# Two-layer cross-attention block on 8 cores: second attention's value and output products with weights and moving data exchanged, and a front with its own banks for each item

**Profile.** One profiled execution on the slowest core, in us unless ns is written; L12 is line 12 of the kernel. 1 busy time (PEld: TensorE's weight loads), 2 busy tenths in 40 slices (PEclk: granted clock), 3 DMA queues, 4 the chain that ended last, 5 costly groups with the idle time before them and its releaser, 6 DMA issues.

```text
span 88.2 us, 1648 instructions; the slowest of 8 cores (86.7 to 88.2 us)
## 1 busy us (share of the span) xinstructions
PE 79.1 (90%) x599; PEld 55.0 (62%) x599; DVE 49.8 (57%) x134; ACT 39.2 (44%) x98; POOL 27.8 (32%) x63
## 2 busy tenths in 40 slices
PE   4999979869999999789788999979999999998990
PEld 1387957527888696326547475567665976694830
DVE  1110549977845464009696699967952548573450
ACT  2501003439664926813938488394606133741110
POOL 6991033350430429889960002300000410020020
PEclk9999999999999999999999999999999999999999
DMA  1979979700000000000000000000000000000011
GB/s 24 275 176 306 284 225 305 245 6 8 12 9 9 5 8 0 4 0 0 0 0 7 0 0 7 0 0 0 0 7 0 0 0 0 0 0 0 7 60 60
DMA packets 3767, 4.52 MB, mean 51 GB/s; under 512 B 1746, under 2 KB 2607, under 8 KB 3759
## 3 DMA queue, kind: packets, MB, share of 16 engines
q1 hardware_dynamic: 3471, 4.33, 17.4%
q10 hardware_dynamic: 288, 0.09, 0.6%
HBM read 4.07 MB, written 0.26 MB: 49 GB/s over the span
## 4 chain that ended last, share of the span: by engine, by line
PE 71%; DVE 16%; ACT 7%; issue 3%; ACTq 0%
DVE neg_max L551 7%; PE PS L824 7%; PE PS L775 7%; PE PS L783 6%; PE PS L934 5%; PE PS L838 5%; ACT probs L720 4%; PE PS L1051 4%; PE PS L1038 3%; PE PS L947 3%; PE PS L1070 3%; PE PS L1029 2%; PE PS L973 2%; PE PS L1083 2%; DVE probsT L567 2%
## 5 line engine op out<-in xcount | busy, mean ns | idle before, releaser
L367 POOL TENSOR_TENSOR rstd<-ve,half_neg 128x2 f32<-128x2 f32 (+1 forms) x12 | 7.9, 662 | 44.7 <-DVE ve L630 35.4
L551 DVE TENSOR_REDUCE neg_max<-PS 128x1 f32<-128x1024 f32 (+1 forms) x8 | 9.6, 1216 | 4.8 <-PE PS L934 4.8
L775 PE MATMUL PS<-warm 128*128 128x512 bf16 x30 | 10.4, 455 | 1.2 <-DVE warm L478 1.2
L720 ACT ACTIVATE probs<-PS,neg_max 128x1024 f32<-128x1024 f32 (+1 forms) x8 | 8.9, 1112 | 3.8 <-DVE neg_max L551 3.6
L483 DVE BATCH_NORM_STATS2 stats<-PS 128x6 f32<-128x256 f32 x16 | 6.1, 421 | 5.7 <-PE PS L824 4.9
L947 PE MATMUL PS<-score_rhs,probs 128*128 128x128 f32 (+1 forms) x64 | 8.2, 271 | 0.5 <-ACT probs L720 0.5
L947 PEld LDWEIGHTS PS<-score_rhs,probs 128*128 128x128 f32 (+1 forms) x64 | 6.7, 140 | 2.6 <-ACT probs L720 1.3
L775 PEld LDWEIGHTS PS<-warm 128*128 128x128 bf16 x30 | 3.4, 115 | 5.6 <-issue 2.8
L783 PE MATMUL PS<-nT,w_qkv 128*128 128x256 f32 (+1 forms) x24 | 6.8, 380 | 0.0
L729 ACT ACTIVATE probsT<-PS 128x512 f32<-128x512 f32 (+1 forms) x8 | 4.5, 563 | 4.5 <-PE PS L947 4.5
L934 PE MATMUL PS<-kT,qT 32*64 32x512 f32 (+1 forms) x44 | 5.3, 621 | 1.2 <-ACT kT L697 0.9
(11 more groups left out here) (133 smaller groups left out, 148.0 us busy)
## 6 DMA issues: line engine op xcount, KB each, us to landing
xT<-in_xT SPq DMA_DIRECT2D x4, 256.0 KB, 5.2
w_qkv<-in_w_qkv SPq DMA_DIRECT2D x1, 896.0 KB, 10.1
w_o<-in_w_o SPq DMA_DIRECT2D x1, 512.0 KB, 10.2
w_out<-in_w_out SPq DMA_DIRECT2D x1, 512.0 KB, 10.5
w<-in_w SPq DMA_DIRECT2D x1, 256.0 KB, 3.2
rows<-in_rows SPq DMA_DIRECT2D x1, 256.0 KB, 10.2
out<-res SPq DMA_DIRECT2D x2, 128.0 KB, 1.8
v_b<-in_v_b SPq DMA_DIRECT2D x1, 128.0 KB, 10.1
```

Of the source, the lines that this page charges most:

```text
L367: return pool.tensor_tensor(dst, src, half_neg[:, 0:n], ALU.pow)
L551: dve.tensor_reduce(neg_max[0:m, t:t + 1], PS[0:m, s_banks(t), :].rearrange("p b k -> p (b k)"), X_AXIS, ALU.max, negate=True).then_inc(s_ ...
L720: act.activation(probs[0:m, t % 4, :], PS[0:m, s_banks(t), :].rearrange("p b k -> p (b k)"), ACT.Exp, bias=neg_max[0:m, t:t + 1], accum_ou ...
L775: pe.matmul(PS[:, bank, :], warm[:, 0:P], warm[:, :], start=True, stop=True)
```

**Starting point.**

| | before |
|---|---|
| time, median of 3 runs | 89.82 us |
| the profiled execution's own time | 89.88 us |
| its span on the slowest core (5) | 88.2 us (all cores: 86.7 to 88.2) |
| TensorE (PE) busy | 79.1 us, 90% |
| VectorE (DVE) busy | 49.8 us, 57% |
| ScalarE (ACT) busy | 39.2 us, 44% |
| GpSimd (POOL) busy | 27.8 us, 32% |
| granted TensorE clock | full throughout |
| chain that ended last | PE 71%, DVE 16%, ACT 7%, issue 3% |

**Reference program.**

```python
x = x + attend(layernorm(x) @ W.T + b, keys=ctx, values=ctx)        # softmax over 77 rows
# 8 heads of 32 over the 1024 tokens of a batch; a segment e of 256 tokens uses
# only 256 >> e columns of its normed input and of its output
x = x + self_attention(norm(layernorm(x)), q_w, k_w, v_w, o_w) + layernorm(x)
# 16 heads of 16, keys and values from ctx, masked; each head has the same 16 x 16 weights
x = x + softmax(mask(q k^T) / 16) v @ Wo.T + bo                     # q from layernorm(x)
n = layernorm(x)
x = x + n @ weight.T + pooled(n) @ disha
```

**Change tried.**

- The product with the second attention's values has the values as the stationary operand (32 columns, two heads) and the turned probabilities as moving data, so its result comes out transposed; eight such products go to four groups of columns. Values no longer carry a column of ones: DVE sums the exponentials (`dn`), takes reciprocals and spreads them over 16 columns for each head, TensorE transposes them (`rx`), ACT copies them, and DVE multiplies (`n1`), once for each half of the heads.
- The output product (`wt`) has the weights stationary, and its result is transposed too; DVE adds the transposed centred input with the output bias (`zb`, `uT`). TensorE turns the sum back (`ff`), from where DVE takes the moments, and ACT adds the mean. The old transposes and copies of `wo` and `uT` fall away, as does Pool's addition of the bias.
- The first attention's row factors are spread by Pool (`rw`) and turned by one transpose. The centring of the last weights (`wf`) is made in the first round of the middle on TensorE, and in DVE's list between the sixth maximum and the second `at`.
- In the front each item keeps banks of its own; normed tiles, keys and queries go into them. Queries are projected once, and the second layout is copied by two DMAs from SBUF to SBUF. The energies of the second tile wait for `n1` of the first. Pool's work on the mask and on one block of keys moves between the powers of the front.

```diff
...
+GROUPS = HC // 2
+BLOCKS = [(0, 0), (1, 0), (1, 1), (2, 1), (2, 2), (3, 2), (3, 3), (4, 3)]
+BLOCK_ORDER = [0, 3, 4, 7, 1, 2, 5, 6]
...
-WQK = (HR + 1) * DH0
+WK = (HR + TURNS - 1) * DH0
...
-ORDER_PE = [("sw", 0), ("fill", 2), ("sc", 0), ("sb", 0), ("sc", 1), ("mix", 0), ("kv", 0), ("sc", 2), ("pt", 0),
-            ("x1", 0), ("fill", 4), ("fill", 1), ("fill", 1), ("pt", 1), ("fill", 1), ("x1", 1), ("nt", 0),
-            ("sc", 3), ("pt", 2), ("kp", 0), ("nt", 1), ("qp", 0), ("x1", 2), ("kp", 1), ("pt", 3), ("vp", 0),
-            ("x1", 3), ("qp", 1), ("nt", 2), ("vp", 1), ("nt", 3), ("kp", 2), ("kp", 3)]
...
...
-
-
-ORDER_POOL = [("r0", 0), ("r0", 1), ("r0", 2), ("r1", 0), ("r1", 1), ("r0", 3), ("r1", 2), ("r1", 3)]
-LOOP_PE = [("sc", 0), ("fill", 1), ("vp", 2), ("vp", 3), ("tu", 0), ("sc", 1), ("tu", 1), ("rr", 0), ("pv", 0),
-           ("tu", 2), ("sc", 2), ("fill", 1), ("tu", 3), ("rr", 1), ("op", 0), ("pv", 1), ("tu", 4), ("sc", 3),
-           ("rr", 2), ("tu", 5), ("zT", 0), ("pv", 2), ("tu", 6), ("e", 0, 0), ("tu", 7), ("rr", 3), ("e", 0, 1),
-           ("op", 1), ("pv", 3), ("tt", 0, 0), ("oz", 1), ("wf", 1), ("tp", 0, 0), ("zT", 1), ("tt", 0, 1),
-           ("e", 1, 0), ("tp", 0, 1), ("fill", 1), ("e", 1, 1), ("tt", 1, 0), ("wo", 0), ("tt", 1, 1), ("tp", 1, 0),
-           ("tp", 1, 1), ("fill", 1), ("uT", 0), ("wo", 1), ("ff", 0), ("uT", 1), ("fill", 2), ("ff", 1),
-           ("fill", 1), ("fill", 1)]
-LOOP_DVE = [("mx", 0), ("mx", 1), ("vo", 2), ("rc", 0), ("tu", 0), ("vo", 3), ("mx", 2), ("tu", 1), ("mx", 3),
-            ("rc", 1), ("at", 0), ("tu", 2), ("mx", 4), ("tu", 3), ("mx", 5), ("op", 0), ("rc", 2), ("at", 1),
-            ("tu", 4), ("mx", 6), ("tu", 5), ("mx", 7), ("tu", 6), ("rc", 3), ("at", 2), ("e", 0, 0), ("tu", 7),
-            ("e", 0, 1), ("at", 3), ("op", 1), ("e", 1, 0), ("n1", 0), ("e", 1, 1), ("wo", 0), ("wf", 0), ("n1", 1),
-            ("wo", 1), ("ff", 0), ("ff", 1)]
...
+ORDER_PE = [("fill", 1), ("sw", 0), ("sb", 0), ("sc", 0), ("fill", 1), ("mix", 0), ("sc", 1), ("kv", 0), ("sc", 2),
+            ("pt", 0), ("x1", 0), ("fill", 1), ("fill", 1), ("fill", 1), ("fill", 1), ("fill", 1), ("fill", 1),
+            ("sc", 3), ("pt", 1), ("nt", 0), ("x1", 1), ("vp", 0), ("pt", 2), ("kp", 0), ("x1", 2), ("pt", 3),
+            ("nt", 1), ("x1", 3), ("qp", 0), ("kp", 1), ("nt", 2), ("nt", 3), ("vp", 1), ("kp", 2), ("kp", 3)]
+ORDER_DVE = [("sw", 0), ("sb", 0), ("st0", 0), ("mix", 0), ("as", 0), ("st0", 1), ("pn", 0), ("st0", 2), ("as", 1),
+             ("st1", 0), ("pn", 1), ("no", 0), ("st0", 3), ("as", 2), ("st1", 1), ("pn", 2), ("as", 3), ("pn", 3),
+             ("no", 1), ("st1", 2), ("st1", 3), ("no", 2), ("vo", 0), ("no", 3), ("vo", 1)]
+ORDER_ACT = [("sw", 0), ("ex", 0), ("kv", 0), ("pt", 0), ("ex", 1), ("no", 0), ("pt", 1), ("nt", 0), ("ex", 2),
+             ("pt", 2), ("ex", 3), ("no", 1), ("pt", 3), ("kh", 0), ("nt", 1), ("no", 2), ("qh", 0), ("no", 3),
+             ("nt", 2), ("kh", 1), ("nt", 3), ("kh", 2), ("kh", 3)]
+
+
+ORDER_POOL = [("r0", 0), ("r0", 1), ("r0", 2), ("r1", 0), ("r0", 3), ("ma", 0), ("r1", 1), ("kb", 0), ("r1", 2),
+              ("r1", 3), ("gr", 0), ("wf", 0), ("kb", 1), ("rw", 0), ("rw", 1), ("xo", 0), ("lp", 0), ("rw", 2),
+              ("xo", 1), ("rw", 3), ("lp", 1)]
+LOOP_PE = [("fill", 1), ("sc", 0), ("vp", 2), ("vp", 3), ("tu", 0), ("sc", 1), ("tu", 1), ("rr", 0), ("wf", 1),
+           ("pv", 0), ("tu", 2), ("sc", 2), ("rr", 1), ("tu", 3), ("pv", 1), ("tu", 4), ("op", 0), ("sc", 3),
+           ("tu", 5), ("rr", 2), ("zT", 0), ("pv", 2), ("tu", 6), ("e", 0, 0), ("e", 0, 1), ("tu", 7), ("rr", 3),
+           ("op", 1), ("pv", 3), ("tt", 0, 0), ("oz", 1), ("tt", 0, 1), ("rx", 0, 0), ("tp", 0, 0), ("tp", 0, 1),
+           ("zT", 1), ("rx", 0, 1), ("e", 1, 0), ("e", 1, 1), ("wt", 0, 0), ("fill", 1), ("wt", 0, 1), ("tt", 1, 0),
+           ("ff", 0), ("rx", 1, 0), ("tt", 1, 1), ("tp", 1, 0), ("rx", 1, 1), ("tp", 1, 1), ("wt", 1, 0),
+           ("wt", 1, 1), ("ff", 1), ("fill", 1), ("fill", 1), ("fill", 1), ("fill", 1), ("fill", 1), ("fill", 1),
+           ("fill", 1), ("fill", 1), ("fill", 1)]
+LOOP_DVE = [("mx", 0), ("mx", 1), ("vo", 2), ("tu", 0), ("rc", 0), ("vo", 3), ("mx", 2), ("tu", 1), ("mx", 3),
+            ("rc", 1), ("at", 0), ("tu", 2), ("mx", 4), ("tu", 3), ("mx", 5), ("wf", 0), ("at", 1), ("tu", 4),
+            ("rc", 2), ("op", 0), ("mx", 6), ("tu", 5), ("mx", 7), ("at", 2), ("rc", 3), ("tu", 6), ("e", 0, 0),
+            ("tu", 7), ("e", 0, 1), ("dn", 0, 0), ("at", 3), ("oh", 1), ("dn", 0, 1), ("op", 1), ("n1", 0, 0),
+            ("n1", 0, 1), ("e", 1, 0), ("e", 1, 1), ("uT", 0), ("dn", 1, 0), ("dn", 1, 1), ("n1", 1, 0),
+            ("n1", 1, 1), ("x3", 0), ("uT", 1), ("x3", 1), ("ff", 0), ("ff", 1)]
+LOOP_ACT = [("ex", 0), ("ex", 1), ("tu", 0), ("tu", 1), ("rr", 0), ("ex", 2), ("ex", 3), ("tu", 2), ("rr", 1),
+            ("tu", 3), ("ex", 4), ("ex", 5), ("tu", 4), ("tu", 5), ("rr", 2), ("zT", 0), ("ex", 6), ("ex", 7),
+            ("tu", 6), ("zb", 0), ("tu", 7), ("rr", 3), ("e", 0, 0), ("e", 0, 1), ("tt", 0, 0), ("tt", 0, 1),
+            ("rx", 0, 0), ("zT", 1), ("rx", 0, 1), ("zb", 1), ("e", 1, 0), ("tt", 1, 0), ("e", 1, 1), ("tt", 1, 1),
+            ("rx", 1, 0), ("rx", 1, 1), ("x3", 0), ("x3", 1)]
...
-        KEY_BANK = [5, 5, 5, 2]
-        NORM_BANK = 4
-        VALUE_BANK = [3, 6, 7, 6]
+        VALUE_BANK = [0, 2, 6, 7]
         MIX_BANK = 5
-        CENTRE_BANK = 5
-        Q_BANK = 2
+        CENTRE_BANK = 7
+        TURN_BANK = 5
         FILL_BANK = 6
         PV_BANK = 6
-        TILE_BANK = [7, 4]
-        X_BANKS = [0, 2, 6, 0]
+        OUT_BANK = 7
+        X3_BANK = [4, 7]
+        FF_BANK = [5, 6]
+        X_BANKS = [0, 2, 6, 4]
...
+            sp.wait_ge(q_sb, C)
+            for turn in range(1, TURNS):
+                m = turn * DH0
+                sp.dma_start(qT[m:P, turn, :], qT[0:P - m, 0, :]).then_inc(q_turned, 16)
+                sp.dma_start(qT[0:m, turn, :], qT[P - m:P, 0, :]).then_inc(q_turned, 16)
...
+            def pair_rec_wide(u):
+
+                pool.wait_ge(rec_ready, u + 1 if u + 1 < PAIRS else PAIRS + 1)
+                pool.tensor_copy(rec0_wide[:, 2 * u:2 * u + 2], rec0[:, 2 * u:2 * u + 2].unsqueeze(2).to_broadcast([P, 2, OWN])
+                                 ).then_inc(rw_ready, 1)
...
+                if kind == "oh":
+
+                    dve.wait_ge(oh_ps, 1)
+                    dve.wait_ge(base_ready, 2 * OWN_TILES)
+                    add_out(n, 1)
+                elif kind == "op":
                     dve.wait_ge(op_ps, n + 1)
                     dve.wait_ge(base_ready, 2 * (n + 1))
-                    for half in range(2):
-                        ps, w = slice(half * OWN, (half + 1) * OWN), D >> (2 * q + half)
-                        dve.tensor_tensor(xo[ps, q, 0:w], PS[ps, bank, D:D + w], xo[ps, q, 0:w], ALU.add).then_inc(x2_ready, 1)
+                    add_out(n, 0)
+                    if n == 0:
+                        add_out(n, 1)
...
+                elif kind == "dn":
+                    i = C * n + c
+                    dve.wait_ge(p1_ready, i + 1)
+                    dve.tensor_reduce(en_sum[:, i], en[:, i], X_AXIS, ALU.add).then_inc(sum_ready, 1)
+                    dve.wait_ge(sum_ready, i + 1)
+                    dve.reciprocal(rec1[:, i], en_sum[:, i]).then_inc(r1_done, 1)
+                    dve.wait_ge(r1_done, i + 1)
+                    dve.tensor_copy(rec_wide[:, i], rec1[:, i].unsqueeze(2).to_broadcast([P, HC, DH1])).then_inc(r1_ready, 1)
+                elif kind == "tt":
+                    i = C * n + c
+                    dve.wait_ge(p1T_ps, 2 * i + 2)
+                    dve.tensor_copy(p1T[:, i, 3:ECH].rearrange("p c q -> p (c q)"), PS[:, e_banks(i), 0:2 * P][:, 1]).then_inc(p1T_dve, 1)
+                elif kind == "uT":
+
+                    dve.wait_ge(wt_ps, n + 1)
+                    dve.wait_ge(zb_sb, C * (n + 1))
+                    dve.tensor_tensor(uT[:, n].rearrange("p c q -> p (c q)"), PS[:, FF_BANK[n], 0:D],
+                                      zbT[:, n].rearrange("p c q -> p (c q)"), ALU.add).then_inc(uT_sb, 1)
                 elif kind == "n1":
-                    dve.wait_ge(o1_ps, C * (n + 1))
-                    both = PS[:, bank, 0:C * PVW].rearrange("p (c h w) -> p c h w", c=C, h=HC)
-                    dve.reciprocal(rec1[:, n], both[:, :, :, DH1]).then_inc(r1_ready, 1)
-                    dve.wait_ge(r1_ready, n + 1)
-                    dve.tensor_tensor(attn1[:, n].rearrange("p (c h d) -> p c h d", c=C, h=HC), both[:, :, :, 0:DH1],
-                                      rec1[:, n].unsqueeze(3).to_broadcast([P, C, HC, DH1]), ALU.mult).then_inc(a1_ready, 1)
+                    i = C * n + c
+                    dve.wait_ge(o1_ps, i + 1)
+                    dve.wait_ge(rx_sb, i + 1)
```

(214 more changed lines are left out.)

216 lines of the change are left out of this document (88 added, 128 removed), and 3 rows, old and new, of the table LOOP_ACT.

**Outcome.** Faster: a run takes 5.4% less time than it did.

The changed kernel takes 85.12 us (median, 84.89 to 85.14) against 89.86 us before: the ratio is 0.9462, with a 95% interval of 0.9445 to 0.9480, so 4.7 us or 5.4% less.

What follows compares the result with a forecast made beforehand. TensorE was taken to bound the late front, a TensorE, DVE and ACT chain the end. Savings of 1.1 (queries), 1.06 (centring) and 3.9 (end), 6.1 us together, minus 1.6 left 4.5: 85.3 us, range 83.6 to 87.2.

Steps and rivals of the forecast that it cites:

- The query projection that falls away: Late front on TensorE: dropping the queries' second projection saves 1.1 us; its replacement DMA hides behind several microseconds of other projections.
- The whole front: Stretch ahead of the middle: its only priced gain was the dropped query projection, 1.1 us.
- Pool's mask work: Front, on Pool: can hold up a power; in the strongest way to no gain it stalls the front by 2 us.
- The centring product: TensorE, ahead of the second tile's energies: the product leaves this stretch, which saves 1.06 us.
- Its subtraction: The centring's subtraction on DVE: moves into the middle, where DVE's maxima are on the chain, and costs 0.8 us.
- The end, from the second tile's first maximum: Chain from that maximum to the last result: summed to 10.2 us instead of 14.1, so 3.9 less.
- both sums of exponentials with their reciprocals: End, second tile, DVE: two sums with reciprocal and spreading stand on the chain with 2.4 us.
- transpose, copy and divisions: End, second tile: transpose, copy and two divisions take 0.9 us of the chain.
- The output product: End, second tile: the output product takes 0.45 us of the chain.
- Turning back: End: turning the result back takes 0.25 us of the chain.
- the value products and the two transposes with their copies: End: most of the 3.9 us gain comes from value products, 2.34 us for two before, and two transposes with copies.
- A lump of 1.6 us: Taken off the 6.1 us gain for the first tile's sums, the centring's subtraction on DVE and Pool's mask work.

**Why the prediction was right in its total, and wrong in several of its terms.**

The measured change is 4.7 us less (89.86 to 85.12); 4.5 less was forecast, with 85.3 us. Two causes make it. The front is shorter: with the old front put back in the changed kernel it took 87.36 us, 2.1 us more by the ratios. And the chain at the end is shorter, 11.20 us from the first maximum of the second own tile's energies to the last result, against 14.13 before. Between the two lie a loss of 0.93 us in the middle and as much regained.

- *The query projection that falls away was put at 1.1 us, and its DMA was said to hide.* That held: with the queries projected twice the kernel took 86.12 us, 1.0 more, and the projection stood in the chain with 1.15 us. The transfers were issued at 29.74 and 30.39 us and landed 2.3 and 2.0 us later, while the scores began at 36.15 us. The Trainium skill, "DMA: Bandwidth & Descriptors", section "Anatomy of one DMA — SWDGE (gpsimd) path", names about 2.0 us of fixed cost for a transfer on GpSimd's path; these went by SyncE's queue, and their 2.0 and 2.3 us come near it.
- *The whole front was put at those 1.1 us.* This missed. The keys that the first scores wait for were ready 2.1 us earlier, and the first maximum came 1.77 us earlier (38.07 against 39.84), since one `fill` product (its result has no use) of 0.39 us now stands ahead of the scores. About 1.1 us come from the items' own banks and the new order: by so much, by the ratios (0.958 and 0.970), the kernel with the queries projected twice is faster than the one with the whole old front. Which of the two, banks or order, was not tried.
- *Pool's mask work was feared to hold up a power of the front.* It did, and it cost nothing on the path. The mask's 2.31 us ran from 21.43 us; the second item's moments were there at 22.4 us, and its power started at 24.27. In that time the chain that ended last goes by TensorE, which worked without a wait from 21.72 to 33.98 us.
- *The centring product was to give 1.06 us at the end.* It gave 0.8: with the centring put back late the second own tile's maximum came 0.8 us later and the kernel took 85.82 us, 0.7 more.
- *Its subtraction was to cost the middle 0.8 us.* Taken by itself this is wrong. With the subtraction out of the middle, the seventh of the eight maxima in the middle stood at the same 16.73 us behind the first (15.80 before). The loss came from another move of the diff, which the prediction did not price: the output product of the first own tile went behind TensorE's fifth turning, and DVE's addition and moments (1.55 us, 53.22 to 54.77) behind the copy that waits for this turning, right ahead of the seventh maximum. With this group back in its old place and the centring late, the seventh maximum came 15.79 us after the first, and the kernel took 84.98 us instead of 85.82. But the group had filled the very gap that the subtraction now stands in. So the two moves belong together, and together they won nothing: 84.98 us without both, 85.12 with both.
- *The end, from the second tile's first maximum, was put at 10.2 us instead of 14.1.* It was 11.20, so 2.9 us were won and not 3.9. The sum went along the wrong engine. It put both sums of exponentials with their reciprocals, 2.4 us, on the path; with the reductions of 1.58 us left out, the kernel took 84.80 us, 0.3 less, and this stretch became 0.12 us shorter. The path goes over the first tile's last layer and TensorE instead:

```profile
73.09 0.42 DVE uT L654
...
73.56 0.44 PE PS L1135 x2
74.00 0.87 PE PS L1138 x4
74.86 0.23 PE PS L1107
75.09 0.55 PE PS L1084 x5
75.64 0.58 PE PS L1099 x16
76.22 0.26 PE PS L1107
76.48 0.58 PE PS L1099 x16
77.05 1.14 PE PS L1123 x8
...
78.21 0.44 DVE uT L654
...
78.69 0.44 PE PS L1135 x2
79.13 0.87 PE PS L1138 x4
```

These are pieces of the chain that ended last in the changed kernel (start us, us, what). From 73.56 us the first tile's turning back and last product (L1135, L1138), the factors' transpose (L1107), the second tile's turning (L1084), two value products (L1099) and the output product (L1123) follow each other on TensorE without a wait, up to 78.19. That is 4.6 us, where the sum had 3.75 (2.4 for the sums, 0.9 for transpose, copy and divisions, 0.45 for the output product). It had none of the 1.3 us of the first tile's last layer. The last exponential ended at 74.58 us, ahead of the second tile's turning at 75.09, so it is not on the path. The output product was estimated at 0.45 us and took 1.14, since both halves of the heads stand in it one behind the other: four products, each in two instructions. Turning back (L1135) took 0.44 instead of 0.25.

- *Most of the end's gain was given to the value products and the two transposes with their copies.* The trace bears that out in parts. From the second tile's first maximum to the end of the last value product it took 8.09 us before and 7.05 after, 1.0 less. Two value products take 1.16 us instead of 2.34. When they were made twice, which added 0.88 us on TensorE, the kernel took 85.88 us, 0.8 more, so TensorE's time here is time of the kernel. The second maximum of the second tile comes 1.55 us after the first instead of 2.46, since neither a value product on TensorE nor a division on DVE stands between the energies any more. From the end of the last value product to the last result it was 6.04 us before (79.85 to 85.89) and 4.15 after (77.05 to 81.20), 1.9 less. Before, this stretch had among its pieces transposes (L1065), the output product (L1070) and two `fill` steps (L775) of 0.43 us each, and after it has no `fill`:

```profile
80.64 0.44 PE PS L1065 x2
81.08 0.43 PE PS L775 x2
81.56 1.13 PE PS L1070 x4
...
83.77 0.43 PE PS L775 x2
84.24 1.15 PE PS L1083 x4
```

These shares are read from the two traces; a kernel with one of them alone was not run. The Trainium skill, "TensorEngine Tiling (Array Packing)", section "Theoretical Speedup", has up to 4 times for a dimension of 32 or less; the value product with 32 stationary columns became 2.0 times as fast here (1.17 to 0.58 us), and it also makes eight products instead of five.

- *A lump of 1.6 us was taken off for DVE's new work.* What was lost is 0.93 us in the middle, by the output product's place, and about 0.2 between the two tiles' energies: with the centring late, as before the change, this stretch took 10.81 us against 10.61 before. DVE's sums of the first tile are in it, with much else, and no run takes them alone. The stretch from the seventh maximum to the first tile's energies became 0.3 us shorter (5.21 against 5.51), which no run assigns.

So the total of 85.3 us hit in good part by luck, because the misses stood against each other: 0.7 too little for the front, 0.3 too much for the centring, 1.0 too much for the end, 0.5 too much for the losses (1.1 instead of 1.6), and 0.3 won that no term had.

**What to carry to other kernels.**

A sum along a chain must change engines where the chain does: look for the last wait of each step on both sides before adding an engine's new work, since 1.6 us of reductions on DVE cost 0.1 to 0.3 us beside TensorE's work, while 1.3 us of the other tile's last layer, which the sum left out, stood in the chain. When a diff reorders lists, price each moved group by what it now stands behind: 1.55 us of DVE work moved behind a copy that waits for TensorE cost 0.9 us, while a new 0.74 us subtraction in the gap that it left cost none. Price such moves together: here the pair won nothing (84.98 us without both, 85.12 with both). Look at what stands ahead of a stage's first product too, since one `fill` of 0.39 us ahead of the first scores took 0.3 us of the front's 2.1. Where TensorE has a stretch without waits, a product put into it moves the end by about what it takes: a projection of 1.15 us moved it by 1.0, doubled passes of 0.88 us by 0.8.

**What was not expected of the hardware.**

The same sixteen instructions of the value product (32 stationary columns, 128 moving, in four groups of columns) took 0.65 us by themselves and only 0.44 us more as a second pass right behind the first (1.09 us for 32; 0.58 and 1.01 us by the pieces of the chain). Here a doubled product understates what one pass takes when it stands alone.
